# AdaLN adapter and top-2 expert layer: sample 1 normalised and turned ahead of route 0, and route 1 turned one block later

### What is the reference?

```python
z = relu(hidden @ Wd[pid] + bd)                    # 256 -> 128
y = hidden + z @ Wu[pid] + bu                      # 128 -> 256
n = (y - mean(y)) * rsqrt(var(y) + 1e-5) * g[pid] + b[pid]

h = n @ Wm + bm
t = h.reshape(tokens * 8, 32)
w = softmax(t @ expert_emb)                        # 16 experts
topw, topi = top_k(w, 2)
hmid = gelu(einsum('td,edi->tei', t, W1) + b1)     # 32 -> 128, each expert
eo = einsum('tei,eio->teo', hmid, W2) + b2         # 128 -> 32
comb = (take(eo, topi) * topw).sum(experts)
out = x + comb.reshape(tokens, 256) @ Wo + bo
```

### What does the change do?

In block 1 TensorE turns sample 1's rows ahead of route 0 and of sample 2's `up`, and VectorE aggregates and normalises sample 1 before it copies route 0. Route 1 is turned, and copied, at the end of block 6 and no longer at the end of block 5; the routes of the later samples stay where they were. The ring of PSUM slots follows: in block 1 `turn` of sample 1, route 0 and `up` of sample 2 hold slots in their new order, and route 1 shares the slot of `up` of sample 3 where it shared that of `logits` of sample 2.

```diff
 def turned_in(k):
 
+    if k == 6:
+        return 1
     s = k // BLOCKS + 1
-    return s if k % BLOCKS == 5 and real(s) else None
+    return s if k % BLOCKS == 5 and s > 1 and real(s) else None
 
 
 def ring_order():
@@ -116,9 +118,9 @@
         else:
             large(("last", 0))
         if k == 1:
+            small(next(uses) % 4, ("turn", 1))
             large(("route", 0))
             small(next(uses) % 4, ("up", 2))
-            small(next(uses) % 4, ("turn", 1))
         if k > 0:
             large(("out", k - 1))
         if k == 1:
@@ -812,9 +814,9 @@
             residual(1)
             choose(0, 4, CHOOSE)
             statistics(1)
-            keep_route(0)
             aggregate(1)
             normalise(1)
+            keep_route(0)
             residual(2)
             statistics(2)
             aggregate(2)
@@ -840,7 +842,9 @@
                         finish(s, int(name[-1]))
                     if k == 5:
                         choose(1, FIRST_STEPS[4][1], CHOOSE)
-                    if g == 5 and real(p + 1):
+                    if k == 6:
+                        keep_route(1)
+                    if g == 5 and p > 0 and real(p + 1):
                         keep_route(p + 1)
                     if k == 1:
                         weight(0, 0)
@@ -1021,9 +1025,9 @@
                 if k == 0:
                     down(2)
                 if k == 1:
+                    turn(1)
                     turn_route(0)
                     up(2)
-                    turn(1)
                 if k > 0:
                     experts(k - 1, 0)
                     experts(k - 1, 1)
```

### What does the profiler show before the change?

The page is one execution under the profiler, slowest core; times in us unless marked ns, Lnnn a source line. Parts: engine busy times, 40 slices in busy tenths (PEclk is TensorE's granted clock), DMA queues, the critical chain, the costliest instruction groups (busy, mean ns, idle before and its releaser), DMA issues.

```text
span 653.4 us, 15018 instructions
## 1 busy us (share of the span) xinstructions
PE 637.1 (98%) x5774; PEld 405.5 (62%) x5774; DVE 532.2 (81%) x1066; ACT 556.7 (85%) x571; POOL 400.2 (61%) x389
## 2 busy tenths in 40 slices
PE   6888999999999999999999999999999999999998
PEld 4655566666666666666666666666666666665565
DVE  2569798998989888898988989898888989978444
ACT  2567788899898898988889898889889888999994
POOL 2236476675666667666666766666675766566573
PEclk9989899999999999999999999999999999999999
DMA  8677696969769495885949689594977759395940
GB/s 232 208 187 189 154 208 146 225 180 223 194 149 227 130 227 154 206 215 136 219 140 225 171 192 218 132 219 146 222 183 168 169 135 222 92 222 110 224 85 33
DMA packets 40465, 116.22 MB, mean 178 GB/s; under 512 B 6090, under 2 KB 27210, under 8 KB 36170
## 3 DMA queue, kind: packets, MB, share of 16 engines
q1 hardware_dynamic: 40010, 115.00, 74.3%
q10 hardware_dynamic: 384, 0.26, 0.2%
HBM read 100.30 MB, written 14.42 MB: 176 GB/s over the span
## 4 chain that ended last, share of the span: by engine, by line
PE 90%; ACT 4%; DVE 2%; DMA 1%; ACTq 1%; issue 1%; SPq 1%; DVEq 0%
PE psum L980 36%; PE psum L989 35%; PE psum L908 5%; PE psum L940 5%; ACT hid L564 3%; PE psum L922 2%; PE psum L886 2%; PE psum L877 2%; PE psum L899 1%; DMA hid<-in_w 1%; ACTq L270 1%; PE psum L945 1%; PE psum L931 1%; DVE wout L776 1%; ACT w_s L548 0%
## 5 line engine op out<-in xcount | busy, mean ns | idle before, releaser
L564 ACT ACTIVATE hid<-psum,b_s 128x1024 f32<-128x1024 f32 x512 | 530.4, 1120 | 60.0 <-PE psum L980 59.9
L464 POOL TENSOR_TENSOR total<-total,wout 128x512 f32<-128x512 f32 x190 | 247.7, 1303 | 152.5 <-DVE wout L776 138.9
L980 PE MATMUL psum<-parts,w_s 128*128 128x512 f32 x1024 | 287.1, 419 | 1.6 <-ACT zT L510 0.6
L776 DVE SCALAR_TENSOR_TENSOR wout<-psum,b_s,wb 128x256 f32<-128x256 f32 x512 | 220.9, 478 | 72.4 <-PE psum L989 70.7
L989 PE MATMUL psum<-hid,w_s 128*32 128x256 f32 x4096 | 249.1, 384 | 0.0
L980 PEld LDWEIGHTS psum<-parts,w_s 128*128 128x128 f32 x1024 | 184.0, 189 | 59.4 <-ACT hid L564 20.5
L989 PEld LDWEIGHTS psum<-hid,w_s 128*32 128x32 f32 x4096 | 120.6, 110 | 113.8 <-ACT hid L564 46.2
L459 POOL TENSOR_TENSOR total<-wout 128x512 f32<-128x512 f32 x32 | 41.4, 1293 | 41.8 <-DVE wout L776 41.8
L446 POOL TENSOR_TENSOR lo<-hT,hi 128x256 fp32r<-128x256 f32 x32 | 23.0, 739 | 30.2 <-ACT hi L527 20.7
L908 PE MATMUL psum<-ynT,wm_s 128*128 128x256 f32 x128 | 37.2, 418 | 1.1 <-ACT ynT L516 1.1
L940 PE MATMUL psum<-wo_s,mixT 128*128 128x256 f32 x120 | 33.9, 405 | 0.0
(11 more groups left out here) (68 smaller groups left out, 411.0 us busy)
## 6 DMA issues: line engine op xcount, KB each, us to landing
wb<-route_scratch SPq DMA_DIRECT2D x116, 512.0 KB, 9.0
parts<-parts_scratch SPq DMA_DIRECT2D x62, 256.0 KB, 6.4
xT<-in_xt SPq DMA_DIRECT2D x16, 256.0 KB, 12.9
pf<-in_prof SPq DMA_DIRECT2D x16, 256.0 KB, 11.4
xin<-in_x SPq DMA_DIRECT2D x16, 256.0 KB, 12.9
parts_scratch<-hi SPq DMA_DIRECT2D x31, 128.0 KB
parts_scratch<-lo SPq DMA_DIRECT2D x31, 128.0 KB
out_rows<-fin SPq DMA_DIRECT2D x15, 256.0 KB, 5.2
```

The source lines that it names most:

```text
L464: nc.gpsimd.tensor_tensor(total[:], total[:], wout[:, g, h * HALF:(h + 1) * HALF], ALU.add).then_inc(summed, 1)
L564: nc.scalar.activation(hid[k % 2][:, j], hidden_banks(n), ACT.Gelu, bias=b1_s[:, e:e + 1]).then_inc(gelu_done, 1)
L776: last = nc.vector.scalar_tensor_tensor(out=wout[:, g, at:at + TOK], in0=expert_bank(k, h)[:, j * TOK:(j + 1) * TOK], scalar=b2_s[:, e:e + 1],
L980: last = nc.tensor.matmul(hidden_banks(n)[:, cols], w1_s[:, e], parts[c][:, cols], start=True, stop=True)
```

### How fast was the old version?

| | |
|---|---|
| time, median of 3 runs (lowest, highest) | 655.12 us (653.60, 656.22) |
| the profiled execution: its time, its span | 655.18 us, 653.4 us |
| busy share of the span: PE, ACT, DVE, POOL | 98%, 85%, 81%, 61% |
| mean granted clock of TensorE | 0.992 |
| PE busy, granted clock, 32 to 36 us | 2.23 of 4.00 us, 0.94 |
| PE busy, granted clock, 36 to 40 us | 4.00 of 4.00 us, 0.63 |
| PE busy, granted clock, 64 to 67 us | 0.60 of 3.00 us, 0.88 |
| PE busy, granted clock, 67 to 70 us | 3.00 of 3.00 us, 0.55 |
| chain that ended last: PE, ACT, DVE, DMA | 90%, 4%, 2%, 1% |

### What did the forecast say?

TensorE, without idle time from 92 us on, was taken to bound the kernel, so the opening's savings would last: 0.9 + 2.56 + 1.23 - 0.8 = 3.9 us, 655.1 - 3.9 = 651.2 us, within 648.9 to 654.2.

### What happened to the run time?

New time over old: 1.0039, so close to no change.

| | before | after |
|---|---|---|
| time, median (runs) | 654.74 us (21) | 657.07 us (21) |
| the profiled execution: time, span | 655.18, 653.4 us | 657.23, 655.4 us |
| chain that ended last: PE, DMA, ACT, DVE, SPq | 90%, 1%, 4%, 2%, 1% | 83%, 5%, 4%, 3%, 3% |
| VectorE's waits for `wb`, 60 to 600 us | 0.6 us | 5.5 us (two waits, of 2.0 and 3.5 us) |

The ratio is 1.0039, with a 95% interval of 1.003 to 1.0048: the changed kernel is slower by 2.6 us by this ratio, and by 2.3 us by the two medians.

What follows compares the result with a forecast made beforehand.

Steps and rivals of the forecast that it cites:

- what the opening saves stays saved: From 92 us on TensorE has no idle time, 28.00 busy of 28.00 us, so the opening's 3.9 us stay gained.
- the 0.9 us of block 1: Block 1: experts' matmuls start near 35.35, not 36.26, about 0.9 us gained; route 0's copy 0.8 us later is borne.
- TensorE's wait for route 1 in block 5, 2.56 us, and 1.23 us of slow clock go: Block 5: route 1, turned a block later, is long chosen; 2.56 us of wait and 1.23 us of slow clock go.
- One hidden bank waits for route 1's copy, put at 0.8 us: Block after route 1's later turn: its copy stands behind sample 3's residual and statistics on VectorE; 0.8 us comes back.
- The rival: Route 1 stored 4 us later, broadcast crowds, sample 1's first weighting waits 5 us or more, clock drops: 657 us; slower, 0.04.

### Why was the prediction wrong?

The forecast was 3.9 us faster; it came out 2.3 to 2.6 us slower. The main cause: as soon as TensorE is 3 us faster, the broadcasts of the routes (`wb`, by which VectorE multiplies the experts' results) land last at two places, for sample 1's second half and for sample 2's first. The second of these holds TensorE for 2.95 us and costs 1.44 us of slow clock behind it, more than was left of the gain. With sample 5's loads moved behind that broadcast, the same changed kernel took 652.22 us, 2.2 us less than the kernel before, where the changed kernel takes 2.3 to 2.6 us more. The step that failed is that what the opening saves stays saved; the 0.9 us of block 1 failed beside it.

Point by point:

- **TensorE's wait for route 1 in block 5, 2.56 us, and 1.23 us of slow clock go.** Right. After the change the eight hidden matmuls start at 63.59 with no wait and take 2.29 us, where they took 3.45 at a granted clock of 0.55. The Trainium skill, "TensorE: Matmul & The Clock Gate", "What's actually happening", has the clock at 1.2 GHz after idleness and at 2.4 GHz when busy; the trace agrees, here and at the stall told below.
- **One hidden bank waits for route 1's copy, put at 0.8 us.** Right: 0.77 us.
- **0.9 us gained in block 1, and route 0's broadcast can bear to be 0.8 us later.** This failed. The experts' matmuls start at 35.70 instead of 36.26, 0.56 us sooner, but route 0's broadcast is issued 1.24 us later, and VectorE's first weighting starts at 42.04 instead of 40.04, behind a wait of 2.73 us. The logit differences of sample 1 stand behind that weighting in VectorE's list (they start at 43.62, before at 43.56), and a hidden bank waits 1.06 us for it. By block 4 nothing was left but 0.1 us (53.87 against 53.95), although block 1's experts ran at full clock here, 1.93 us, and took 3.23 us before. That difference of clock is no sure gain of the change, nor was it forecast: with block 1 in its old order and only route 1 turned later they took 1.93 us too, and with the new order and route 1 turned in the middle of block 6 they took 2.51 us. Where they took 1.93 us in both orders, the old one is the quicker: from the start of block 1's six gelus to block 4's hidden matmuls it took 23.15 us (29.08 to 52.23, one execution), the new one 23.83 to 24.58 us (four executions, of four kernels; 24.47 in the changed kernel). Block 1's part alone took 655.06 us, a ratio of 1.0017 (1.0005 to 1.0029); the 0.7 to 1.4 us just told fit that loss. Block 1's experts ran below full clock in two of the three profiled executions with the old order and in one of the five with the new, which is too few to say what the order does to the clock.
- **TensorE is busy 28.00 of 28.00 us from 92 us on, so what the opening saves stays saved.** This is the step that decided, and it failed. The full window said that TensorE had no slack at that pace; it did not say how much slack the transfers had, and they had none. Before the change VectorE already waited 0.57 us for sample 2's first broadcast:

```profile
124.47 1.66 DVE L776 SCALAR_TENSOR_TENSOR wout<-psum,b_s,wb 128x256 f32<-128x256 f32 x4 [0.57 <-DMA wb<-route_scratch]
```

  After the change this broadcast lands at 124.87, no sooner than before, while TensorE and VectorE are ahead. VectorE waits twice:

```profile
102.86 1.66 DVE L778 SCALAR_TENSOR_TENSOR wout<-psum,b_s,wb 128x256 f32<-128x256 f32 x4 [2.05 <-DMA wb<-route_scratch]
...
104.57 1.20 PE L984 MATMUL psum<-parts,w_s 128*128 128x512 f32 x4 [0.79 <-DVE wout L778]
...
124.94 1.66 DVE L778 SCALAR_TENSOR_TENSOR wout<-psum,b_s,wb 128x256 f32<-128x256 f32 x4 [3.48 <-DMA wb<-route_scratch]
...
126.66 1.19 PE L984 MATMUL psum<-parts,w_s 128*128 128x512 f32 x4 [2.95 <-DVE wout L778]
...
127.78 3.37 PE L993 MATMUL psum<-hid,w_s 128*32 128x256 f32 x32
```

  The last line is the price of the stall beside its length: 32 matmuls in 3.37 us, not 1.93, with a granted clock of 0.57 in the window from 128 to 132 us.
- **The rival, put at 657 us: route 1's broadcast crowds with the transfers behind it, and the clock drops again.** It came out at 657.07 us, though a little farther on than it was told: sample 1's first weighting, which was to wait 5 us or more, doesn't wait; its second half does (2.05 us), and then sample 2's first (3.48 us). The crowding and the fall of the clock were seen rightly; that the time agrees to 0.1 us, with the waits elsewhere and of other lengths, is luck. The rival deserved far more than a chance of 0.04.

The chain that ended last shows the mechanism. Before the change this stretch is TensorE alone; after it, it runs through SyncE's queue and two transfers (start, us, what):

```profile
91.89 4.95 SPq L305
...
96.89 3.01 SPq L308
...
99.95 3.54 SPq L308
...
103.59 1.51 SPq L327
...
105.78 7.03 DMA route_scratch<-routeT
...
114.13 10.73 DMA wb<-route_scratch
```

SyncE issues the transfers from one list. The stores of sample 3's parts (its normalised, projected rows, split in two; L305, L308) are issued from 91.21, behind sample 1's second broadcast (85.15) and sample 5's loads (87.20 to 90.26), and their issuing alone lasts till 103.49; route 2's store comes at 105.78, takes 7.03 us to land, and the broadcast issued behind it lands at 124.87. Before the change route 2's store came 1.04 us later (106.82) and yet its broadcast could be issued 1.36 us sooner (111.46 against 112.82). The change makes this worse at both ends: TensorE is due at this point 2.4 us sooner, and route 1's store at 71.09 leaves the transfers idle ahead of it (a share of 0.09 from 68 to 72 us, before 0.36) and crowded behind it (1.14 from 92 to 96 us, before 0.92). How much each end costs is not settled. With route 1 stored at 67.04 instead, and the engines as fast, the kernel took 655.72 us, by the medians 1.4 us less than the changed kernel, but the intervals of the two ratios overlap (1.0004 to 1.0045, and 1.003 to 1.0048); with sample 2's parts moved into the idle stretch, and route 1 stored as late as ever, 653.28 us. In the kernel before, that move of sample 2's parts made no difference (654.46 us, ratio 0.9997), since there TensorE itself set the time.

The Trainium skill, "DMA: Bandwidth & Descriptors", "Queues, rings and completion order", says that each DMA engine works through the descriptors of one issuing queue in their order. The traces fit this: a route's store of 128 KB whose broadcast could be issued 1.73 us behind it when the queue had run dry took 4.08 us behind the loads of one half sample's parts, and 7.03 us behind more.

Route 1's later turn alone, with block 1 as before, gives most of the loss: 656.37 us, a ratio of 1.0035 (1.0022 to 1.0049), with the same two waits (2.17 and 3.63 us).

### What carries over to other kernels?

An engine that is busy 100% of a window says that the engine is the limit, not that it is the only one: before counting a saving as kept, look down the same stretch for the waits of every other engine on transfers, and take any wait at all, even 0.57 us off the critical chain, as a sign that little may be left there. Where transfers are issued from one list, what lies ahead of an urgent one in it is part of its price; moving 0.9 MB that nobody needed for another 58 us behind it was worth 4.9 us here. Block 1's low clock was there in one execution and not in another with the same order, so look at several before a clock is counted as gained. Last, a move that takes an engine's wait away may do so by starting a transfer later, so ask where the queue is idle meanwhile.

### What was not expected of the hardware?

Issuing itself can take long where much has just been issued. Storing sample 3's parts took SyncE 1.23 us for the first two transfers before the change, 6.5 us behind the last of sample 5's loads, and 5.63 us for the same two after it, 0.95 us behind them; in the kernel that loads sample 5 later it took 1.16 us.

```profile
94.70 1.23 SPq L303 DMA_DIRECT2D parts_scratch<-hi  x2
95.97 6.70 SPq L306 DMA_DIRECT2D parts_scratch<-lo  x2
```

```profile
91.21 5.63 SPq L305 DMA_DIRECT2D parts_scratch<-hi  x2
96.89 6.60 SPq L308 DMA_DIRECT2D parts_scratch<-lo  x2
```

```profile
90.36 1.16 SPq L305 DMA_DIRECT2D parts_scratch<-hi  x2
91.56 5.65 SPq L308 DMA_DIRECT2D parts_scratch<-lo  x2
```

The first two lines are the timeline before the change, the next two that after it, the last two that of the change with sample 5 loaded later. The two stores behind take long in all three (6.70, 6.60 and 5.65 us), so the long issue is moved and shortened, not gone. What in the queue holds SyncE is not shown.
